# Pacing the dispatch of a mixture of experts by the steps of its shared experts, and moving the last shared chunks ahead of the routed ones

### Which function is being tuned?

```python
t = x.reshape(-1, d)                         # 16 * 748 tokens of 128 (layer-normed)
hs = gelu(einsum('td,nfd->ntf', t, sw1) + sb1[:, None, :])
shared = einsum('ntf,ndf->td', hs, sw2) + sb2.sum(axis=0)
probs = softmax(t @ gate_w.T + gate_b)
top_v, top_i = top_k(probs, 2)
cw = zeros_like(probs).at[arange(T)[:, None], top_i].add(top_v)
hr = gelu(einsum('td,efd->etf', t, rw1) + rb1[:, None, :])
oe = einsum('etf,edf->etd', hr, rw2) + rb2[:, None, :]
routed = einsum('etd,te->td', oe, cw)
h = h + shared + routed                      # h from before the layer norm
```

### What does the change do?

`EARLY` goes from 21 to 24, so the list of chunks has all 24 shared ones first and the 54 routed ones last. `LATE` goes away with the additions between steps: all 16 `add_pair` follow the last chunk. Each indexed transfer of the dispatch, from the fifth on, waits until a step of the shared experts has ended (`hid_used` counts steps whose down matmuls are done): transfer number `x` waits for `x - 3` steps, at most 184 of the 192 shared steps.

```diff
-    EARLY = 21
+    EARLY = 24
     LAG, RING, UPS, WEIGHTS, ROWS_IN, AHEAD = 3, 4, 4, 4, 6, 4
     chunks = ([("shared", j) for j in range(EARLY)] + [("routed", i) for i in range(ROUTED)] +
               [("shared", j) for j in range(EARLY, CHUNKS)])
...
     EVAC, BACK, TURN = 1, 4, 4
-    LATE = starts[shared_at[EARLY]] + 10
+    START = 4
...
                     for n in range(N):
                         top = ROWS[n % TILES]
+                        if n + N * k >= START:
+                            pool.wait_ge(hid_used, min(n + N * k - START + 1, starts[routed_at[0]] - 2 * TURN))
                         pool.indirect_dma_start(out=slots, out_offset=bass.IndirectOffsetOnAxis(
                             ap=places[0:top, k, n:n + 1], axis=0), in_=rows[0:top, n, :], in_offset=None
                             ).then_inc(scattered, 16)
...
                 for f in range(ENDS):
                     m = chunk_of[f]
                     split_hid(f)
-                    if f >= LATE and (f - LATE) % 2 == 0:
-                        add_pair((f - LATE) // 2)
...
                 keep(len(chunks) - 1)
                 give_back(len(chunks) - 1)
-                for b in range((ENDS - LATE + 1) // 2, B):
+                for b in range(B):
                     add_pair(b)
```

### What did one profiled run look like?

The page is one execution under the profiler, slowest core; times in us unless marked ns, Lnnn a source line. Parts: engine busy times, 40 slices in busy tenths (PEclk is TensorE's granted clock), DMA queues, the critical chain, the costliest instruction groups (busy, mean ns, idle before and its releaser), DMA issues. The chain is left out here.

```text
span 3231.6 us, 56269 instructions
## 1 busy us (share of the span) xinstructions
PE 2805.1 (87%) x16922; PEld 2239.4 (69%) x16922; DVE 2394.6 (74%) x4399; ACT 1872.5 (58%) x3098; POOL 1009.6 (31%) x873
## 2 busy tenths in 40 slices
PE   8975999999999999419999999588855799799994
PEld 8975665665566665318999999588844688688883
DVE  4544888888888886787999999367737666577775
ACT  3343466666666666308888888244422577577773
POOL 0033000000000000204555555233302577466664
PEclk9988899999999999769999999699977899899997
DMA  1138444344354341002332222230040211277767
GB/s 51 33 139 275 63 67 57 51 65 59 49 65 61 51 62 23 27 5 81 88 88 85 85 89 85 70 125 0 0 157 14 89 47 48 84 239 245 250 193 228
DMA packets 149262, 290.48 MB, mean 90 GB/s; under 512 B 23006, under 2 KB 77981, under 8 KB 142220
## 3 DMA queue, kind: packets, MB, share of 16 engines
q1 hardware_dynamic: 135564, 264.13, 33.4%
q0 software_dynamic: 13568, 24.75, 2.3%
HBM read 203.15 MB, written 87.11 MB: 90 GB/s over the span
## 5 line engine op out<-in xcount | busy, mean ns | idle before, releaser
L840 DVE TENSOR_REDUCE part_max<-to_dve 128x1 f32<-128x374 f32 (+1 forms) x1536 | 743.8, 540 | 164.5 <-PE to_dve L750 149.9
L902 ACT ACTIVATE probs<-score 128x748 f32<-128x748 f32 x768 | 579.6, 794 | 405.0 <-PE score L770 403.7
L750 PE MATMUL to_dve<-k_stack,q_stack 127*128 127x374 f32 (+1 forms) x1536 | 509.1, 377 | 32.0 <-DMA k_stack<-k_parts 31.9
L750 PEld LDWEIGHTS to_dve<-k_stack,q_stack 127*128 127x128 f32 (+1 forms) x1536 | 272.5, 190 | 300.2 <-DVE part_max L840 251.9
L2458 DVE TENSOR_TENSOR m_hid_lo<-m_hid,m_hid_hi 128x512 fp32r<-128x512 f32 x408 | 288.9, 709 | 161.8 <-ACT m_hid_hi L2431 161.8
L770 PE MATMUL score<-q_stack,k_stack 128*128 128x374 f32 x1536 | 395.0, 339 | 0.0
L1357 DVE TENSOR_TENSOR f_hid_lo_c<-f_hid_c,f_hid_hi_c 128x748 fp32r<-128x748 f32 x256 | 349.9, 1376 | 42.7 <-ACT f_hid_hi_c L1340 39.9
L680 POOL TENSOR_TENSOR h<-h,o_rows 128x256 f32 (+2 forms) x96 | 49.3, 531 | 946.1 <-DVE o_rows L863 946.1
L1253 POOL TENSOR_TENSOR f_acc_c<-f_acc_c,f_gate_c 128x748 f32<-128x748 f32 x112 | 253.0, 2259 | 259.6 <-DVE f_gate_c L1373 259.3
L786 PE MATMUL o_sum<-probs,v_sb 128*17 128x374 f32 (+1 forms) x3072 | 315.8, 483 | 16.4 <-ACT o_cols L893 14.0
L1335 ACT ACTIVATE f_hid_c<-f_up_c,c_b 128x374 f32<-128x374 f32 x512 | 268.5, 571 | 76.3 <-DVE f_hid_lo_c L1357 52.0
(11 more groups left out here) (412 smaller groups left out, 6166.6 us busy)
## 6 DMA issues: line engine op xcount, KB each, us to landing
m_weights<-e_records SPq DMA_DIRECT2D x54, 1028.0 KB, 6.6
f_gate_c<-c_gates SPq DMA_DIRECT2D x128, 374.0 KB, 3.4
q_stack<-q_parts SPq DMA_DIRECT2D x128, 187.0 KB, 5.4
k_stack<-k_parts SPq DMA_DIRECT2D x128, 187.0 KB, 9.2
e_slots<-blank SPq DMA_DIRECT2D x54, 260.0 KB, 3.7
m_row_in<-e_slots SPq DMA_DIRECT2D x54, 260.0 KB, 2.9
m_weights<-e_sums SPq DMA_DIRECT2D x16, 640.0 KB
e_records<-rec_parts SPq DMA_DIRECT2D x16, 512.0 KB, 3.7
```

What stands on the lines that cost most here:

```text
L750: last = pe.matmul(ring[bank][0:ROWS[c], 0:HALF], q_stack[its_slot][0:MAX_ROW, head, c * P:c * P + ROWS[c]], k_stack[its_slot][0:MAX_ROW, ...
L840: dve.tensor_reduce(part_max[0:ROWS[c], head, c, half:half + 1], ring[bank][0:ROWS[c], 0:HALF], AX.X, ALU.max).then_inc(used, 1)
L902: act.activation(probs[:, s % 2, head, :, :], score[e % 2][:, :, 0:HALF], ACT.Exp).then_inc(prob_done, 1)
```

### How fast was the old version?

| | before |
|---|---|
| median of 3 runs | 3232.8 us (3232.4 to 3235.39) |
| the profiled execution's own time | 3233.3 us |
| its span | 3231.6 us |
| mean granted TensorE clock | 0.933 of full |
| TensorE (PE) busy | 2805.1 us, 87% |
| VectorE (DVE) busy | 2394.6 us, 74% |
| ScalarE (ACT) busy | 1872.5 us, 58% |
| GpSimd (POOL) busy | 1009.6 us, 31% |
| dispatch, L2348, 192 transfers | 199.5 us busy |
| return of the routed results, L2354, 216 transfers | 213.8 us busy |

### What did the forecast say?

TensorE was taken to bound shared and routed steps, transfers the wait for routed rows and the end. Routed chunks starting 28 us later, less 1.5 (drain) and 4 (additions), gave +22.5, rounded to 23: 3256 us, between 3248 and 3263.

### Did it help?

The kernel now needs 0.6% more time.

The changed kernel takes 3252.91 us (median of 8 runs, 3252.17 to 3254.66), beside 3233.48 us (median of 8 runs, 3231.57 to 3235.7) for the kernel before, taken alongside. The ratio is 1.006, with a 95% interval from 1.0049 to 1.0071: slower by 19.4 us, or 0.6%.

A forecast was written before the change was run, and what follows sets the result against it.

The forecast's parts named there:

- TensorE is the limit of a shared step: Dispatch: TensorE busy for all of a 50 us window, 1.49 us per shared step; three moved chunks, 24 steps, add 35.8 us.
- Behind the routed chunks the same steps were free: Kernel's end: three late shared chunks are free; from the last return transfer, pairs take 69.8 us whatever TensorE does.
- granted 4 us to the additions: Kernel's end: without VectorE steps between them, 16 additions come an estimated 3.3 us apart, not 3.6, giving back 4 us.
- Part of the cost is given back: Before the first routed rows: TensorE's idle time falls from 16.4 to 9 us, and routed chunks start 28 us later.
- The waits hold back the last transfers: Dispatch end: last five transfers released together at 184 finished steps; first routed rows at 2807.5 + 5 x 1.3 + 5.0 = 2819.
- The last routed chunk was to drain 1.5 us sooner: End of the routed chunks: the last one drains without steps behind it, about 1.5 us sooner.
- The rival of the forecast: Kernel's end: additions at 1.8 us each, tail about 27 us shorter, end at 3233 us; chances 0.02 faster, 0.04 same.

### Why was the prediction right?

The forecast was 3256 us, between 3248 and 3263; it measured 3252.91 us. The main cause of the slower time is the later start of the routed chunks, 27.9 us in the trace: 19.7 us of it come with the new order alone, the other 8.2 us with the waits in the dispatch. Everything from there to the end of the kernel hangs on it, and only 6.4 us came back at the end.

**TensorE is the limit of a shared step, so moved steps cost their full time.** This held. TensorE ran 233 matmuls and was busy for all 50 us of the same window of the dispatch before and after. Three chunks, 24 steps of 1.49 us, are 35.8 us; it reached the first routed rows at 2810.6 where it had been there at 2774.5, 36.1 us later.

**Behind the routed chunks the same steps were free.** This held in the main. With the three late chunks left out of the kernel before, and the additions at the end, it took 3225.34 us in place of 3232.84: 36 us of TensorE work were worth 7.5 us there. The forecast had called the end independent of TensorE and granted 4 us to the additions that share VectorE with those steps; 6.4 to 7.5 us is what they cost. The end of the kernel is a chain of another kind. The pairs of routed results are fetched from DRAM, added and stored, and each of GpSimd's 16 additions waits for its fetch in every trace. In the changed kernel, with TensorE idle, the window of the additions reads:

```profile
3196.00:3247.00 51.00, 0.00 (x0) 0.00 (x0) 15.33 (x16) 0.00 (x0) 29.66 (x16) 0.50 1.05 333
```

And the waits of the end of that kernel (who waited for what: us in total, times, longest us):

```profile
POOL h L2364 <- DMA m_weights<-e_sums: 26.0, 16, 6.3
```

The last two numbers of the window are the busy share of the DMA engines, 1.05 and so full, and the GB/s that they moved, 333. GpSimd is busy for 29.7 of the 51 us and VectorE for 15.3. The Trainium skill, "DMA: Bandwidth & Descriptors", section Specifications, gives about 358 GB/s as what HBM leaves to one core. The 333 GB/s lie below that, but a window of the kernel before, where the weights of a routed chunk are fetched, lies above it, with 407 GB/s:

```profile
2820.00:2822.00 2.00, 2.00 (x11) 1.60 (x10) 1.97 (x4) 1.30 (x3) 0.99 (x2) 1.00 0.97 407
```

So the traces show busy DMA engines at the end of the kernel; that 358 GB/s is the limit there they do not show.

**Part of the cost is given back, since TensorE had been idle for 16.4 us.** This held, and it is the largest part of why the order alone costs 9 us and not 36. With the new order and no waits in the dispatch the pause was gone and the kernel took 3241.84 us. Its first routed rows were turned at 286.6 us after the start of the dispatch (2809.30 - 2522.70) in place of 266.9: 35.8 us of moved work less the 16.4 us of pause is 19.4, and 19.7 were measured. From there to the last return it took 367.8 us in place of 371.0, the end took 63.1 in place of 69.8, and its stage began 1.3 us sooner: 8.6 us between the two spans, 9.0 between the medians. With one chunk of 11.9 us moved in place of three, the pause fell to 3.6 us and the time stayed (ratio 0.9995, 0.9986 to 1.0004). That fits a price that starts where the moved work is longer than the pause; no run moved two chunks.

**The waits hold back the last transfers.** This held: the first routed chunk was forecast for 2819 and came at 2818.28. That it is so close is partly luck. The forecast added five issues of 1.3 us to 2807.5, and then 5.0 us counted from the start of the last transfer, though only four issues lie between the first and the last of five; the first started 0.5 us later than 2807.5, at 2808.04, the last at 2813.09, and landing and reading back took 5.2 us. That this is all that the waits cost was left unsaid in the forecast, and the runs show it: with the transfers allowed 12 steps ahead in place of 4, all waits kept, the pause vanished and the time fell to 3242.64 us, within 1 us of the 3241.84 us with no waits, and the ranges of the two overlap. The waits alone, put into the old order, took 3255.44 us, since there 29 transfers and not 5 were left for the end and TensorE waited 38.2 us.

**The steps of the sum that were mis-sized.** The last routed chunk was to drain 1.5 us sooner, for which the forecast named no row, and 0.3 us were measured from the first routed rows to the last return. The cause is GpSimd. Its timeline in the changed kernel, and VectorE's last hand-over:

```profile
3178.98 0.69 DVE L2478 TENSOR_TENSOR m_gated<-m_back,m_row_in 128x512 f32<-128x512 f32 x1 [0.75 <-PE m_back L2408]
...
3178.34 0.98 POOL L2356 DMA_INDIRECT e_sums<-m_gated,m_row_in  x1 [1.48 <-DVE m_gated L2478]
3181.21 0.98 POOL L2356 DMA_INDIRECT e_sums<-m_gated,m_row_in  x1 [1.88 <-issue]
3182.49 0.98 POOL L2356 DMA_INDIRECT e_sums<-m_gated,m_row_in  x1 [0.30 <-issue]
```

VectorE hands over the last chunk at 3179.7, but GpSimd is at the first transfer of the chunk before it and needs until 3189.9 for the eight, with a gap of 1.88 us that no row explains. In the kernel before, the last two chunks were handed over 7.35 us apart (3149.18 and 3156.53), here 2.1 us; yet from the first of these two to the last return it took 12.7 us there and 12.1 here. An earlier drain on the engines in front of GpSimd mostly makes its queue longer. The end itself was to give back 4 us and gave 6.4, because the additions came 3.17 us apart ((3243.82 - 3196.25) / 15), in place of 3.60 before, and not the estimated 3.3, for which the forecast named no row either. The sum was 28 - 1.5 - 4 = 22.5 us, rounded up to 23; with the measured terms it is 27.9 - 0.3 - 6.4, less 0.5 for a stage that began sooner, 20.7 us in the two profiled spans and 19.4 in the medians.

**Where the 6.4 us came from** can be read in the traces, and no run moves the additions and leaves the chunks. From the last return to the end it took 69.8 and 69.9 us in the two kernels with three shared chunks behind the routed ones (the second has the waits added), 68.2 us with two, and 63.0 to 63.4 us in the four with none. In the kernel before, VectorE had steps of the late chunks between its additions, and it did them in the order of the program. Its timeline, and then a window of the same kernel:

```profile
3176.85 2.58 DVE L2483 TENSOR_TENSOR h<-h,m_weights 128x768 f32<-128x768 f32 x1
3179.35 2.92 DVE L2458 TENSOR_TENSOR m_hid_lo<-m_hid,m_hid_hi 128x512 fp32r<-128x512 f32 x2
3182.20 0.95 DVE L2483 TENSOR_TENSOR h<-h,m_weights 128x768 f32<-128x768 f32 x1
...
3165.00:3205.00 40.00, 25.57 (x96) 17.68 (x94) 32.20 (x31) 15.12 (x26) 19.45 (x11) 0.84 0.90 280
```

GpSimd was through with its half of the third pair at 3176.4 (it started at 3174.55, for 1.82 us), and VectorE added the other half only at 3182.20. The store of that pair and the fetch of a later one wait for this, in SyncE's timeline of the same kernel:

```profile
3183.17 0.38 SPq L2323 DMA_DIRECT2D out_dram<-h  x1
...
3184.14 0.54 SPq L2314 DMA_DIRECT2D m_weights<-e_sums  x1
```

In the window the DMA engines were busy for 0.90 of the time, at 280 GB/s, and not full at 333. Over the whole end GpSimd waited 31.4 us for fetches before and 26.0 us after. The rival of the forecast, additions at GpSimd's own 1.8 us, did not come: the fetches set the pace, as doubted there.

### What carries over to other kernels?

Work of the limiting engine is not worth the same in all places: behind a point from which another resource sets the end it is mostly free (here some 28 of 36 us), and moved in front of that point it costs its length, less the idle time that it fills. Before moving work to fill a pause, measure the pause and move no more than fits; here one chunk of three fitted. When a producer is paced by its consumer's steps, the number to work out is how many items are still to be issued when the last pacing step is done, times the issue time, plus landing and reading back. Keep that shorter than the work the consumer has left.

### What did the runs show of the hardware?

A pause of TensorE costs somewhat more than its length. In the changed kernel TensorE pauses from 2810.56 to 2818.28; three windows, in the pause, right after it and 7 us after its end, are (the clock is third from the end):

```profile
2814.00:2818.00 4.00, 0.00 (x0) 0.00 (x0) 0.00 (x0) 0.00 (x0) 0.07 (x1) 0.52 0.41 118
2819.00:2824.00 5.00, 5.00 (x16) 4.13 (x15) 2.67 (x4) 1.19 (x2) 0.00 (x0) 0.50 0.32 119
2825.00:2830.00 5.00, 5.00 (x25) 4.06 (x24) 3.00 (x5) 3.75 (x7) 0.00 (x0) 1.00 0.02 3
```

After 7.7 us without a matmul TensorE worked at half of full, 1.2 GHz, and did 16 matmuls in 5 us; then it had 2.4 GHz again and did 25. From the first routed rows to the last return the changed kernel took 370.7 us, the same order without a pause 367.8 us (no waits) and 368.7 us (twelve steps ahead, 3178.74 - 2810.09), so 2 to 3 us seem to lie in this. The length of the pause doesn't show in it: five kernels with a pause of 3.6 to 38.2 us in front of the routed rows took 369.5 to 371.0 us for that stretch. No run changes the clock alone. The Trainium skill, "TensorE: Matmul & The Clock Gate", section "What's actually happening", says that the throttled state is the default and that activity releases it. The trace agrees, with the 0.50 and 1.00 of these rows.

Pacing the dispatch made it lighter for GpSimd and no faster: 188.0 us busy in place of 199.5, a median of 959 ns for a transfer in place of 987 ns. Nothing waited for that.
